# Moving ACT's normalisation ahead of its first splittings, and Pool's shift and scale ahead of its sums, in the projections of a gated cross-attention kernel

## The diff under test

In ACT's list the normalisation of the next batch moves ahead of the high parts of the keys. In Pool's list the shift and scale of the next batch move ahead of the key sums, in batches 1 to 6; in batch 0 they stay behind the sums. No operation is added or removed.

```diff
# ACT
                     if not is_first(b):
                         keep_v(b)
+                    if not is_last(b):
+                        normalise(b + 1)
                     for i in (0, 1):
                         hi_part(act, b, i)
-                    if not is_last(b):
-                        normalise(b + 1)
# Pool
                         for i in (1, 2, 3):
                             lo_part(pool, b - 1, i)
+                    if not is_first(b) and not is_last(b):
+                        scale_and_shift(b + 1)
                     for i in (0, 1):
                         rope_sum(pool, nc.gpsimd, b, i)
-                    if not is_last(b):
+                    if is_first(b):
                         scale_and_shift(b + 1)
```

## The program it belongs to

```python
# B, S, D = 8, 512, 256; 16 heads of 16
def attention(query, key, value):
    q, k, v = proj(query, Wq, bq), proj(key, Wk, bk), proj(value, Wv, bv)
    q = q * cos + rotate_half(q) * sin
    k = k * cos + rotate_half(k) * sin
    attn_w = softmax(einsum('bhqd,bhkd->bhqk', q, k) * scale)
    out = einsum('bhqk,bhkd->bhqd', attn_w, v)
    return einsum('bsd,ed->bse', merge_heads(out), Wo) + bo

x = x + tanh(g_xattn) * attention(layernorm(x), ctx, ctx)
x = x + tanh(g_ffn) * ffn_fake_quant(layernorm(x))
```

## The kernel as it stood

| | us |
|---|---|
| median of three runs | 604.42 (602.25 to 606.8) |
| profiled execution | 602.7 |
| its span | 600.9 |
| PE busy | 565.9 (94%) |
| DVE busy | 533.6 (89%) |
| ACT busy | 442.1 (74%) |
| Pool busy | 253.7 (42%) |

### One profiled run, no edit

The page is one execution under the profiler, slowest core; times in us unless marked ns, Lnnn a source line. Parts: engine busy times, 40 slices in busy tenths (PEclk is TensorE's granted clock), DMA queues, the critical chain, the costliest instruction groups (busy, mean ns, idle before and its releaser), DMA issues. The chain is left out here.

```text
span 600.9 us, 18561 instructions
## 1 busy us (share of the span) xinstructions
PE 565.9 (94%) x6592; PEld 262.3 (44%) x6592; DVE 533.6 (89%) x693; ACT 442.1 (74%) x873; POOL 253.7 (42%) x371
## 2 busy tenths in 40 slices
PE   7999999998899989999999999999999989888985
PEld 3655655233344434444444444444444433333364
DVE  4799989999999979899899899899899775799888
ACT  2667667257777877797797797798798672788694
POOL 8599989701333434214214215215214311665400
PEclk8999999999999999999999999999999999999999
DMA  8759887542332334233333234235222000000035
GB/s 290 242 161 302 244 189 214 139 104 69 73 76 60 73 65 73 53 84 76 53 75 84 53 69 89 53 64 86 62 62 48 3 2 0 2 2 0 0 106 176
DMA packets 61255, 55.21 MB, mean 92 GB/s; under 512 B 11040, under 2 KB 58784, under 8 KB 61216
## 3 DMA queue, kind: packets, MB, share of 16 engines
q1 hardware_dynamic: 61216, 54.70, 36.2%
HBM read 37.62 MB, written 16.78 MB: 91 GB/s over the span
## 5 line engine op out<-in xcount | busy, mean ns | idle before, releaser
L908 ACT ACTIVATE prob<-st_ps 128x512 f32<-128x512 f32 x512 | 280.7, 597 | 71.3 <-PE st_ps L765 64.2
L765 PE MATMUL st_ps<-q,k 98*32 98x512 bf16 x2048 | 178.9, 380 | 6.1 <-ACT prob L908 4.9
L968 DVE TENSOR_REDUCE negm<-xT_ps 128x2 f32<-128x1024 f32 x128 | 154.6, 1207 | 8.4 <-PE xT_ps L338 7.8
L968 DVE TENSOR_REDUCE negm<-v_ps 128x2 f32<-128x1024 f32 x128 | 154.4, 1206 | 6.3 <-PE v_ps L338 6.3
L789 PE MATMUL pv_ps<-prob,v_u 128*32 128x512 f32 x1024 | 132.8, 592 | 0.7 <-ACT prob L908 0.7
L765 PEld LDWEIGHTS st_ps<-q,k 98*32 98x32 bf16 x2048 | 56.9, 95 | 96.3 <-ACT prob L908 41.1
L338 PE MATMUL xT_ps<-k,q 96*32 96x512 bf16 x1024 | 78.4, 379 | 1.4 <-DVE negm L968 1.3
L338 PE MATMUL v_ps<-k,q 96*32 96x512 bf16 x1024 | 78.4, 380 | 1.1 <-DVE negm L968 1.0
L1157 POOL TENSOR_TENSOR msplit<-negm,onesf 128x16 bf16<-128x16 f32 x32 | 7.1, 223 | 129.8 <-DVE negm L968 129.8
L1177 POOL TENSOR_TENSOR normal<-turned,recip 128x256 f32<-128x256 f32 x32 | 19.9, 622 | 78.7 <-DVE recip L982 78.7
L789 PEld LDWEIGHTS pv_ps<-prob,v_u 128*32 128x32 f32 x1024 | 31.8, 110 | 25.8 <-issue 2.0
(11 more groups left out here) (153 smaller groups left out, 807.6 us busy)
## 6 DMA issues: line engine op xcount, KB each, us to landing
qk_parts<-parts SPq DMA_DIRECT2D x96, 128.0 KB, 2.7
k<-qk_parts SPq DMA_DIRECT2D x192, 64.0 KB, 2.7
q<-qk_parts SPq DMA_DIRECT2D x192, 64.0 KB, 3.0
ctx<-in_ctxT SPq DMA_DIRECT2D x8, 512.0 KB, 4.7
X<-in_x SPq DMA_DIRECT2D x8, 512.0 KB, 8.5
out<-X SPq DMA_DIRECT2D x7, 512.0 KB, 2.9
q<-mrow SPq DMA_DIRECT2D x64, 4.0 KB, 2.6
wf<-in_w_down SPq DMA_DIRECT2D x1, 704.0 KB, 5.0
```

Of the source, the lines that this page charges most:

```text
L765: last = nc.tensor.matmul(score_bank(i)[lo:lo + COLS, :], k6[g][:, h, kt * P + lo:kt * P + lo + COLS], q6[g][:, h, :], start=True, stop=True)
L908: nc.scalar.activation(prob[kt % 2][:, h, :], score_bank(HPU * kt + h)[:], ACT.Exp, scale=SCALE).then_inc(exp_done, 1)
L968: nc.vector.tensor_reduce(negm[g % 2][:, lo:lo + 2], pair[:], op=ALU.max, axis=AX.X, negate=True).then_inc(mx_read, 1)
```

## Forecast, written ahead of the run

The prediction took the loop between VectorE and Pool in the projection batches as the bound. About 14 us over six batches, less about 1.5 us of hidden store waits, gave 604.4 + 12.5 = 617 us, 8 in 10 between 611 and 621.

## On the chip

Change in run time: +1.4%.

The kernel after takes 612.14 us (610.71 to 612.64) against 603.34 us (602.04 to 606.8) in the same comparison: a ratio of 1.0144, 95% interval 1.0118 to 1.0169. The profiled execution after took 610.71 us, its span is 608.9 us (before: 602.7 and 600.9).

What follows compares the result with a forecast made beforehand.

Steps and rivals of the forecast that it cites:

- That VectorE and Pool form the loop that ends last: Middle projection batches: their mutual waits are only 0.26 and 0.63 us, so the loop grows from 11.76 to about 14.1 us.
- The size of the block: Pool's four small operations, 2.58 us, delay the first key sum about 2.5 us; less contention may return 0.2 to 0.3.
- strongest way to another end: Small operations shrink while VectorE idles, TensorE's saved wait counts: 603 us; within 1%: 0.07, faster by over 1%: 0.03.
- That the loop grows in six batches: Projection batches 1 to 6: each grows from 11.76 to about 14.1 us, about 14 us in all.
- from the stores: Late in the projections Pool waits 0.83 us for stores; slower batches hide that and more, about 1.5 us in all.
- That ACT's earlier normalisation brings nothing: It removes TensorE's wait for xn, 0.3 to 0.4 us a batch, but the VectorE and Pool loop ends last.
- That nothing behind the stage makes up for a later end: After the projections, no later work was expected to recover the delay of their end.

## Looking back

### Why the prediction was right in direction and too large in size

The main cause of the measured outcome is the place of Pool's shift and scale. Ahead of the key sums it stands in the loop that links VectorE and Pool, and VectorE, whose order is fixed, waits 1.94 us a batch for the first key sum instead of 0.26 us. With Pool's move alone the kernel took 610.42 us, and with ACT's move alone 604.13 us, against 603.62 us before. With ACT's changed order kept and the same block put where Pool has idle time, it took 602.61 us and the wait was 0.42 us. The rest of the loss, 1.2 us in the profile, stands at the end of the stage, where TensorE's granted clock fell to 0.50.

- **That VectorE and Pool form the loop that ends last: right.** The period of a middle batch went from 11.76 to 13.25 us. Of these 1.49 us the longer wait gives 1.94 - 0.26 = 1.68 us, and the query rests, which no longer meet a Pool operation, give 1.46 - 1.27 = 0.19 us back.
- **The size of the block: the step that missed most.** The sum carried the block at 2.58 us, the price at its old place, and forecast a period of 14.1 us. At its new place it costs 1.67 us. Two of its operations (4 elements a partition) went from 0.65 to 0.19 us each, which gives the 0.91 us. Before, they ran beside VectorE's key rests, whose two inputs both lie in SBUF; after, beside the last key rotations, which read PSUM, or beside an idle VectorE. The prediction named this shrinking as its strongest way to another end, an unchanged or slightly faster kernel. It happened, but only the addition and the product in front of the power shrank. The power stayed at 1.02 us, so the loop still grew.
- **That the loop grows in six batches: five, and a step back.** In batches 1 to 5 the lag of VectorE's key rests behind the kernel before grew by 1.5 us each. In batch 6 VectorE's wait grew by only 2.19 - 1.40 = 0.79 us, since Pool's 0.83 us wait for a store was gone, and the query rests fell from 2.12 to 1.28 us: no net change. In batch 7 the block isn't there, and the same shorter rests bring the lag from 7.45 to 6.62 us. Against six full steps (6 x 1.5 = 9.0 us) these two batches gave back 2.4 us. Forecast was 1.5 us, from the stores; it had no term for the rests.
- **That ACT's earlier normalisation brings nothing: right in the whole time.** With it alone the ratio was 1.0006 (0.9988 to 1.0023), though in that profile TensorE once waited 2.33 us for xn, its granted clock fell to 0.51, and that batch took 13.29 us. In the kernel with both moves, TensorE's waits for xn are gone, and it waits for xnT instead, 6.4 us in four times between 30 and 90 us.
- **That nothing behind the stage makes up for a later end: right, 401.6 us against 401.3; but the stage's end itself lost 1.2 us that had no term in the sum.** After an emptier last batch and an idle 1.89 us TensorE was granted a clock of 0.50, and the last scores and fillers of the stage, which hold back the next one, ran at 1.03 us where they took 0.60. The attention stage started 7.81 us late instead of 6.62. With six more filler matmuls (they only keep TensorE busy) in that wait the clock stayed at 1.00, and the gap from VectorE's last rotation to its first maximum fell from 1.82 to 0.64 us, in one profile.

The sum with measured terms: 5 x 1.50 - 0.05 - 0.83 + 1.19 = 7.8 us to the start of the attention stage, and 0.25 us in it, together 8.0 to 8.1 us, where the profiled spans differ by 8.0. The medians differ by 8.8 us. Forecast were 12.5 us and 617 us; the range of 611 to 621 us holds the measured 612.14 us near its low end. That has some luck in it: by estimate, 612.14 - 1.19 = 610.95 us without the loss at the stage's end, which was not forecast, and with Pool's move alone, whose profile lacks that loss, the kernel took 610.42 us. Both lie just under the range.

### What to carry to other kernels

When two engines hand work back and forth, look for the stretch between "its input arrives" and "the other engine's wait ends"; a block of 1.67 us moved into it cost 1.5 us a round here, in each round in which nothing else held Pool up, and the same block a few places earlier, where its engine waits anyway, cost nothing. Price a moved operation by what will run beside it at its new place, not by its row at the old one. Where a later stage end empties TensorE, look at the granted clock in the first matmuls behind it.

### What the runs showed of the hardware that was not expected

- An addition or a product of Pool on 4 elements a partition takes 0.19 to 0.20 us beside a VectorE rotation or an idle VectorE, and up to 0.65 us beside a VectorE operation with two SBUF inputs. The contention goes the other way as well: two key rests beside Pool's second sum take 2.35 us, the first of them 1.74 us, while two query rests with Pool idle at their start take 1.27 us. The Trainium skill, "SBUF — State Buffer", section "Who interferes with whom", says that a VectorE instruction with two SBUF inputs contends with a GpSimd instruction that reads SBUF, and that one with at most one SBUF input does not, outside its two-port modes. The trace agrees: beside the key rotations, which take their data from PSUM and their table from SBUF, the small operations take 0.19 us.
- TensorE's granted clock fell to 0.50, its lower level of 1.2 GHz, from about 113 to 119 us, behind 1.89 us of waiting in a batch in which it had also waited 1.13 us for xnT. With Pool's move alone, and 1.51 us of waiting at the same place, it stayed at 1.00, and so it did behind four waits of 1.60 to 1.62 us earlier in the kernel with both moves. With ACT's move alone it fell to 0.51, from 36 to 38 us, behind 2.33 us of waiting. What decides whether it falls was not settled: each is one profile.
